# The end of attention, reordered: late denominators on TensorE, per-tile finish, early projection, early load

**Trace summary.** One profiled execution on the slowest core, in us unless ns is written; L12 is line 12 of the kernel. 1 busy time (PEld: TensorE's weight loads), 2 busy tenths in 40 slices (PEclk: granted clock), 3 DMA queues, 4 the chain that ended last, 5 costly groups with the idle time before them and its releaser, 6 DMA issues. The chain is left out here.

```text
span 3236.7 us, 45667 instructions
## 1 busy us (share of the span) xinstructions
PE 3108.0 (96%) x16824; PEld 2008.9 (62%) x16824; DVE 2109.0 (65%) x3825; ACT 1611.1 (50%) x3268; POOL 2053.7 (63%) x924
## 2 busy tenths in 40 slices
PE   6998999999999999999999999994999999999997
PEld 5775444544554544544545545532898899899996
DVE  6887788787788788788788787832332333333355
ACT  3441466566656556656566565661443343243343
POOL 2543699899899899899899899894011111111136
PEclk9997899999999999999999999996999999999998
DMA  4665432001001022111011101002324333333366
GB/s 128 207 208 166 144 140 99 13 24 47 24 24 50 21 56 60 30 34 47 17 34 43 37 17 42 24 21 81 115 65 104 72 94 74 71 94 72 77 199 231
DMA packets 132833, 251.45 MB, mean 78 GB/s; under 512 B 30603, under 2 KB 35723, under 8 KB 130085
## 3 DMA queue, kind: packets, MB, share of 16 engines
q1 hardware_dynamic: 113744, 207.61, 20.1%
q0 software_dynamic: 17440, 40.32, 6.0%
q10 hardware_dynamic: 1461, 1.11, 0.1%
HBM read 133.06 MB, written 118.62 MB: 78 GB/s over the span
## 5 line engine op out<-in xcount | busy, mean ns | idle before, releaser
L1257 DVE TENSOR_REDUCE home_mxp<-p_ps_a 128x1 f32<-128x512 f32 x2021 | 1253.6, 680 | 267.9 <-PE p_ps_a L1456 265.4
L1176 ACT ACTIVATE p_PR<-p_ps_b 128x512 f32<-128x512 f32 x2048 | 1061.5, 604 | 645.5 <-PE p_ps_b L1470 627.8
L1037 POOL TENSOR_TENSOR p_PP<-p_PP,p_PR 128x2048 f32<-128x2048 f32 x223 | 1022.8, 4587 | 57.5 <-ACT p_PR L1176 36.3
L1456 PE MATMUL p_ps_a<-home_K,home_Q 96*128 96x512 f32 x2021 | 805.2, 429 | 8.1 <-PEq L58 4.8
L1470 PE MATMUL p_ps_b<-home_Q,home_K 98*128 98x512 f32 x2048 | 788.0, 425 | 7.0 <-ACT p_PR L1176 6.8
L1033 POOL TENSOR_TENSOR p_PP<-p_PR 128x2048 f32<-128x2048 f32 x127 | 583.3, 4593 | 79.3 <-ACT p_PR L1176 75.3
L1456 PEld LDWEIGHTS p_ps_a<-home_K,home_Q 96*128 96x128 f32 x2021 | 381.1, 192 | 331.2 <-DVE home_mxp L1257 211.6
L1470 PEld LDWEIGHTS p_ps_b<-home_Q,home_K 98*128 98x128 f32 x2048 | 384.8, 190 | 309.0 <-ACT p_PR L1176 238.7
L1815 POOL DMA_INDIRECT pairs_d<-p_YE,p_token x70 | 108.0, 1544 | 728.1 <-DVE p_YE L2112 668.0
L1480 PE MATMUL p_ps_pv<-p_PR,p_VS 128*32 128x512 f32 x4096 | 514.7, 603 | 0.0
L1933 ACT ACTIVATE p_hf<-p_ps_h 128x384 f32<-128x384 f32 (+1 forms) x256 | 112.0, 438 | 528.8 <-PE p_ps_h L85 521.9
(11 more groups left out here) (213 smaller groups left out, 3315.0 us busy)
## 6 DMA issues: line engine op xcount, KB each, us to landing
weights_w_raw<-in_L_ffn_w SPq DMA_DIRECT2D x16, 2048.0 KB, 8.7
xe_d<-p_SR SPq DMA_DIRECT2D x20, 1056.0 KB, 10.6
home_Q<-qh_d SPq DMA_DIRECT2D x64, 256.0 KB, 3.8
weights_w_raw<-pairs_d SPq DMA_DIRECT2D x16, 1024.0 KB, 7.6
p_XE<-xe_d SPq DMA_DIRECT2D x16, 792.0 KB, 4.8
pairs_d<-p_SR SPq DMA_DIRECT2D x10, 1024.0 KB, 6.3
p_XE<-xe_d SPq DMA_DIRECT2D x16, 528.0 KB, 3.7
p_X<-in_x SPq DMA_DIRECT2D x8, 1024.0 KB, 7.9
```

The source lines that it names most:

```text
L1037: nc.gpsimd.tensor_tensor(PP[:, buf, :, :], PP[:, buf, :, :], PR[:, tile_at(u, tile), :, :], ALU.add).then_inc(add_made, 1)
L1176: nc.scalar.activation(PR[:, tile_at(u, kt), j, :], ps_b[:, n % BK, :], ACT.Exp, scale=SCALE).then_inc(ex_made, 1)
L1257: nc.vector.reduce_max(mxp[:, a // (S // CH), a % (S // CH):a % (S // CH) + 1], ps_a[:, bank, :], AXX).then_inc(a_read, 1)
L1456: nc.tensor.matmul(ps_a[:, bank, :], QS[u % QK][0:96, j, t * P:(t + 1) * P], KS[u % KV][0:96, kb * CH:(kb + 1) * CH], start=True, stop=Tru ...
```

**Old kernel.**

- time of the kernel, median: 3234.61 us
- the profiled execution's own time, and its span in the trace: 3238.44 us, 3236.7 us
- busy share of the span: TensorE, VectorE, ScalarE, GpSimd: 96%, 65%, 50%, 63%
- last exponential of attention ends: 2190.00 us
- TensorE's granted clock, 2185 to 2190, 2196 to 2202, 2202 to 2206, 2211.7 to 2215.3 us: 1.00, 0.52, 1.00, 0.50
- the eight last sends issued, median time to landing: 2248.72 to 2258.80 us, 2.3 us
- a small GpSimd operation just after VectorE's split of weights ended: 0.20 us
- first matmul of the experts: 2269.18 us

**Task.**

```
scores = einsum('bhqd,bhkd->bhqk', q, k) / sqrt(32)
attn   = softmax(scores);  out = einsum('bhqk,bhkd->bhqd', attn, v)
src    = rmsnorm(x + out @ ow + ob, norm1_w)          # 4096 tokens x 512
probs  = sigmoid(src @ gate_w); sel = top_k(probs, 2)  # 8 experts
# each expert takes up to 1280 rows, in order of the tokens:
h = gelu(padded_x[e] @ w1[e]);  y = h @ w2[e]
result = rmsnorm(src + weighted sum of the two experts' rows, norm2_w)
```

**Modification.** The late tiles' denominators of the last unit (groups 3 and 4, `DIRECT = 3`) are taken by TensorE from each tile's exponentials, without GpSimd's sums. Inversion, product, and high and low part are done for each tile of 128 tokens. The output projection of the three other key heads is begun ahead (two token tiles before the last key tile, two behind it), and the last head's part is added when it is there; the fourth token tile's sum lies in a bank of `ps_b`. The SyncE queue loads the first two blocks of expert 0's rows within the attention block, into a buffer placed over the attention's memory. VectorE's split of expert 0's first weights waits for GpSimd's last routing operation.

```diff
@@ -754,6 +754,7 @@
     assert D_LATE == 1 and min(GROUPS[-1]) >= KT - V_LATE
     ADDS = sorted((tiles[k], n, k) for n, tiles in enumerate(GROUPS) for k in range(1, len(tiles)))
     MULTI = [n for n, tiles in enumerate(GROUPS) if len(tiles) > 1]
+    DIRECT = 3
     GROUP_OF = {t: n for n, tiles in enumerate(GROUPS) for t in tiles}
     assert len(MULTI) % 2 == 0 and sum("".join(BASE).count(x) for x in "D") == NS
 
@@ -881,6 +882,10 @@
 
             eng.sem_inc(gate_sem, 1)
 
+        def last_home(t):
+
+            return ps_b[:, 0, :] if t == TT - 1 else ps_a[:, (TAIL + t) % AK, :]
+
         def unit(c, g):
             return KV * c + g
 
@@ -982,8 +987,13 @@
             store_src(NC - 1)
             for sem in (src_st, y_in):
                 sp.wait_ge(sem, 16 * NC)
+            sp.wait_ge(zero_st, 16 * (NZ + 2))
+            sp.wait_ge(den_mm, NS * NU)
+            sp.wait_ge(pv_mm, KT * NU)
             sp.wait_ge(sent, 16 * 2 * TT * NC)
-            sp.wait_ge(zero_st, 16 * (NZ + 2))
+            gate(sp)
+            for b in range(2):
+                kept.load_block(sp, 0, b)
 
         @block.gpsimd
         def _(pool):
@@ -1119,9 +1129,8 @@
             def body(c, first=False, last=False):
                 for g in range(KV):
                     for n in range(len(ADDS)):
-                        if last and g == KV - 1 and ADDS[n][1] == NS - 1:
-                            continue
-                        add(unit(c, g), n, first and g == 0)
+                        if not (last and g == KV - 1 and ADDS[n][1] >= DIRECT):
+                            add(unit(c, g), n, first and g == 0)
                         if first:
                             continue
                         if (g, n) == POWER_AT:
@@ -1186,6 +1195,12 @@
 
                 act.wait_ge(att_made, u + 1)
                 nc.scalar.activation(at_hi[:, g, :], ps_den[:], ACT.Copy).then_inc(ath_made, 1)
+
+            def high_part(t):
+
+                cols = slice(t * P, (t + 1) * P)
+                act.wait_ge(att_made, NU + t)
+                nc.scalar.activation(at_hi[:, KV - 1, cols], pvs[:, cols], ACT.Copy).then_inc(ath_made, 1)
 
             def squares(c, t, projected):
                 act.wait_ge(a_read, projected)
@@ -1236,7 +1251,8 @@
                 body(c)
             body(NC - 1)
             values_out(NU)
-            high(NU - 1, KV - 1)
+            for t in range(TT):
+                high_part(t)
             for t in range(TT):
                 squares(NC - 1, t, TAIL + t + 1)
             sigmoid_exp(NC - 1)
@@ -1289,13 +1305,26 @@
                 dve.wait_ge(ath_made, u + 1)
                 nc.vector.tensor_tensor(at_lo[:, g, :], ps_den[:], f32(at_hi[:, g, :]), ALU.subtract).then_inc(atl_made, 1)
 
-            def project_out(c, t, at):
+            def attend_part(t):
+
+                cols = slice(t * P, (t + 1) * P)
+                dve.wait_ge(inverted, TT * (NU - 1) + t + 1)
+                dve.wait_ge(pvs_made, NU)
+                nc.vector.tensor_tensor(pvs[:, cols], pvs[:, cols], ps_den[:, cols], ALU.mult).then_inc(att_made, 1)
+
+            def low_part(t):
+                cols = slice(t * P, (t + 1) * P)
+                dve.wait_ge(att_made, NU + t)
+                dve.wait_ge(ath_made, NU + t)
+                nc.vector.tensor_tensor(at_lo[:, KV - 1, cols], pvs[:, cols], f32(at_hi[:, KV - 1, cols]), ALU.subtract).then_inc(atl_made, 1)
+
+            def project_out(c, t, at, home=None):
 
                 count, bank = at
                 dve.wait_ge(a_mm, count + 1)
                 if t == 0:
                     dve.wait_ge(y_in, 16 * c + 16)
-                nc.vector.tensor_tensor(SR[:, c % 2, t, 0:D], ps_a[:, bank, :], SR[:, c % 2, t, 0:D], ALU.add).then_inc(a_read, 1)
+                nc.vector.tensor_tensor(SR[:, c % 2, t, 0:D], ps_a[:, bank, :] if home is None else home, SR[:, c % 2, t, 0:D], ALU.add).then_inc(a_read, 1)
 
             def normalise(c, t):
                 dve.wait_ge(rstd_made, c + t + 1)
@@ -1419,13 +1448,15 @@
             for c in range(1, NC - 1):
                 body(c)
             body(NC - 1, last=True)
-            for part in range(TT):
-                invert(NU - 1, part)
-            attend(NU - 1)
-            low(NU - 1, KV - 1)
             for t in range(TT + 1):
                 if t < TT:
-                    project_out(NC - 1, t, (TAIL + t, (TAIL + t) % AK))
+                    invert(NU - 1, t)
+                    attend_part(t)
+                if t > 0:
+                    low_part(t - 1)
+            for t in range(TT + 1):
+                if t < TT:
+                    project_out(NC - 1, t, (TAIL + t, (TAIL + t) % AK), last_home(t))
                 if t > 0:
                     normalise(NC - 1, t - 1)
             for t in range(TT):
@@ -1436,6 +1467,7 @@
             invert_sums(NC - 1)
             ranks_out(NC - 1, (TAIL + 2 * TT + 2, (TAIL + 2 * TT + 2) % AK))
             sum_chosen(NC - 1)
+            dve.wait_ge(placed, PLACED * NC)
             for k in range(DK):
                 dve.wait_ge(kept.w1h_made, k + 1)
                 nc.vector.tensor_tensor(kept.w1l[:, k, :], kept.w1_raw[:, k, :], f32(kept.w1h[:, k, :]), ALU.subtract).then_inc(kept.w1l_made, 1)
@@ -1499,8 +1531,26 @@
 
                 for j in range(G):
                     last = nc.tensor.matmul(ps_den[HD * j:HD * (j + 1), :], ones[:, 0:HD], PR[:, tile_at(u, kt), j, :], start=False, stop=(kt == KT - 1))
-                if kt == KT - 1:
+                if kt == GROUPS[GROUP_OF[kt]][-1]:
                     last.then_inc(den_mm, 1)
+
+            def project_begun(t):
+
+                if t < TT - 1:
+                    take((TAIL + t, (TAIL + t) % AK))
+                else:
+                    pe.wait_ge(ex_made, NSC * NU)
+                if t == 0:
+                    pe.wait_ge(atl_made, NU - 1)
+                for g in range(KV - 1):
+                    toks = slice(t * P, (t + 1) * P)
+                    mm3(nc, last_home(t), at_hi[:, g, toks], at_lo[:, g, toks], ow_hi[:, g, :], ow_lo[:, g, :], g == 0, False)
+
+            def project_ended(t):
+                pe.wait_ge(atl_made, NU + t)
+                toks = slice(t * P, (t + 1) * P)
+                g = KV - 1
+                mm3(nc, last_home(t), at_hi[:, g, toks], at_lo[:, g, toks], ow_hi[:, g, :], ow_lo[:, g, :], False, True).then_inc(a_mm, 1)
 
             def project_out(c, t, at):
                 bank = take(at)
@@ -1571,6 +1621,8 @@
                                         if not (first and g == 0):
                                             pe.wait_ge(pvs_made, u)
                                     values(u, g, values_at - KT)
+                                    if last and g == KV - 1 and GROUP_OF[values_at - KT] >= DIRECT:
+                                        tile_denominators(u, values_at - KT)
                                 values_at += 1
                             elif what == "D":
                                 if sums_at < NS:
@@ -1579,7 +1631,8 @@
                                 else:
                                     if sums_at == NS and not (first and g == 0):
                                         pe.wait_ge(atl_made, u)
-                                    denominators(u, sums_at - NS)
+                                    if not (last and g == KV - 1 and sums_at - NS >= DIRECT):
+                                        denominators(u, sums_at - NS)
                                 sums_at += 1
                             elif at is None:
                                 continue
@@ -1616,11 +1669,15 @@
                 body(c)
             body(NC - 1, last=True)
             for kt in range(KT - V_LATE, KT):
+                if kt == KT - 1:
+                    project_begun(0)
+                    project_begun(1)
                 values(NU - 1, KV - 1, kt)
-                if kt in GROUPS[-1]:
-                    tile_denominators(NU - 1, kt)
+                tile_denominators(NU - 1, kt)
+            project_begun(2)
+            project_begun(3)
             for t in range(TT):
-                project_out(NC - 1, t, (TAIL + t, (TAIL + t) % AK))
+                project_ended(t)
             for t in range(TT):
                 rows_transposed(NC - 1, t, (TAIL + TT + t, (TAIL + TT + t) % AK))
             logits(NC - 1, (TAIL + 2 * TT, (TAIL + 2 * TT) % AK), TAIL + 2 * TT)
@@ -1631,17 +1688,21 @@
 
 
 
+BLOCKS = [3, 3, 2, 2]
+STARTS = [sum(BLOCKS[:b]) for b in range(len(BLOCKS))]
+
+
 def phase_experts(nc, xe_d, w1, w2, kept, pairs, out_rows, norm2):
 
 
-    TILES = [3, 3, 2, 2]
+    TILES = BLOCKS
     NB = len(TILES)
...
@@ -2211,11 +2266,19 @@
 
 
 
+AHEAD = 24768
+
+
 class Kept:
 
 
 
-    def __init__(self, nc, s):
+    def __init__(self, nc, s, xe_d):
+        with Scope(nc, "first") as home:
+            home.sb("before", [P, AHEAD])
+            self.XE = home.sb("XE", [P, 2, max(BLOCKS), DX])
```

(28 more changed lines are left out.)

**After the run.** New time over old: 0.9943, so faster.

The changed kernel took 3216.98 us (median of 5 runs, 3213.42 to 3219.08), the kernel before 3234.61 us (5 runs on the same chip, 3232.96 to 3236.96). The ratio is 0.9943, with a 95% interval from 0.9933 to 0.9954: 17.6 us faster. The profiled execution of the changed kernel took 3213.42 us and has a span of 3211.7 us.

What follows compares the result with a forecast made beforehand. TensorE was taken as the bound only in parts: the last unit ends in an unoverlapped chain through all engines. Gains of 1 + 9 + 3 - 1 + 2.5, about 14.5 us, gave 3220 us, range 3213 to 3229.

Steps and rivals of the forecast that it cites:

- 17 us more on 3220: Tail's denominators, values and projections on TensorE, 17 us, double at half rate; with sends slowed more, the kernel takes 3236 us.
- The denominators: End of last unit: 8.3 us new work against 6.99 us wait and 1.94 us denominator; denominators end perhaps 1 us earlier.
- Behind the denominators: From denominators to last normalisation: first add some 5 us after them, then VectorE about 1.4 us a tile; 9 us gained.
- a finishing quarter: Last quarter of a token tile's projection on TensorE, left after the three begun ahead; takes 0.7 us.
- The split of the weights: VectorE's split, delayed behind GpSimd's small operations, frees four of them, 3 us; running beside the sends may give back 1 us.
- The load: First expert's rows, whose load waited for the next block, are loaded from this one; gains 2.5 us.
- The way to the other side: Strongest counter-case: TensorE runs the tail at half rate, its 17 us of work double and sends slow more; 3236 us.

**Why the prediction was right, and where its account was wrong.**

**The main cause.** The kernel became 17.6 us faster between the late key tiles of attention's last unit and the first expert. The largest single part is that TensorE no longer waits for GpSimd's sum of tiles 9 to 12 before the last denominators. With that sum put back and everything else as changed, the last normalisation came 7.2 us later behind the product with the values of tile 9 (42.29 against 35.09 us), TensorE stood idle for 7.04 us, and the kernel took 3224.9 us beside 3236.02 us for the kernel before: 11.1 us of gain are left of 17.6. In the changed kernel that stretch, from the values of tile 9 to the last normalisation, is itself 11.1 us shorter than before (46.19 to 35.09 us); the other 3.9 us of it come from the projection ahead and the finish (inversion, product, high and low part) per token tile together. Behind it 2.3 us come from the delayed split of weights and 4.1 us from the early load.

**The time.** Forecast were 3220 us, 3213 to 3229; measured were 3216.98 us. Every term had the right sign, and their sum was 3 us short (14.5 us of 17.45 that the traces show). Two of its figures are loosely rounded: four operations at 1.11 instead of 0.20 us are 3.6 us and not 3, and 17 us more on 3220 are 3237 us and not 3236.

**The denominators: forecast 1 us sooner, measured 2.84 us.** The forecast set 8.3 us of new work against 6.99 us of wait and one denominator at half rate. It left out that the matmuls next to it behind the wait were at half rate too, though a row said 1.94 us for work that takes 1.03. With the sum put back the time from the last scores to the next matmul grew by 7.11 us, and the same matmuls behind that took another 2.69 us; new are 2.61 us of denominators ahead of the last scores and 4.4 us of projection ahead.

**Behind the denominators: forecast 9 us, measured 8.26 us.** The first addition of a projected tile comes 6.01 us behind the denominators (forecast 5) and the last 4.66 us after it. VectorE's finish in four pieces takes 6.03 us and holds it until then; the forecast had counted only TensorE's matmuls there (4.2 us, and 0.7 us for a finishing quarter).

**The step that failed is the account.** The forecast put 1 us on the denominators without GpSimd's sum, and 9 us behind them, on the early projection and the per-tile finish ("the gain comes behind them"). But the 4.4 us of projection that stand ahead of the last tile are work that was moved, not removed: counted against the denominators, they made these look nearly free of gain and the rest look large. The time came out right all the same, since the sum over the stretch is the same wherever it is cut. Without any projection ahead the denominators ended 4.70 us sooner, what follows them took 5.19 us longer, and the last normalisation came 0.5 us later. With the last group finished in one piece it came 0.8 us later. With both taken away it came 1.9 us later in the trace, and an estimated 3.5 us later when a half-rate spell of 1.6 us that this one trace lacks is added. So each can stand in for the other, and they are worth about 3.5 to 3.9 us as a pair, not 9. Between two engines that follow one another, a forecast has to be made for the end of the stretch; an account cut at a point that the change itself moves says nothing on which part of the change is worth what.

**The split of the weights: forecast 3 us less 1 us for the sends beside it, measured 3.34 less 1.08 us.** With VectorE's wait taken out again GpSimd's four operations took 1.03 to 1.11 us again, with it 0.20 to 0.23 us, and the first two sends, 1.12 and 0.99 us without the wait, pay part of it back (1.35 and 1.84 us). The Trainium skill says in "SBUF — State Buffer", section "Who interferes with whom", that a VectorE instruction with two inputs in SBUF contends with a GpSimd instruction that reads SBUF. The trace agrees: the split has two such inputs, and GpSimd's operations beside it took some five times as long (1.11 against 0.20 us).

**The load: forecast 2.5 us, measured 4.09 us.** The forecast gave no working for its 2.5 us. The SyncE queue issued the load 2.41 us behind the start of the last send; in the experts' block of the kernel before it was 6.52 us. With the load put back there, 3.8 us were lost.

**The way to the other side** was that TensorE would run the new tail at half rate. It ran at full rate (a granted clock of 1.00) from tile 10 to the last finished projection, and was idle there for 0.30 us at most at a time. In the kernel before and the variants the first matmuls of this stretch behind each idle time of 2.81 to 7.04 us were at half rate. The Trainium skill says in "TensorE: Matmul & The Clock Gate", section "Part 1: The HAM clock gate", that an idle TensorE falls to half rate and activity releases it. These idle times agree with it.

**What to carry to other kernels.**

At the end of a stage, look for the engine that waits there for a helper that is fast enough everywhere else: here an addition that is hidden in the units before (TensorE is busy for 998 of the 1000 us from 1000 to 2000 us) cost 7 us in the last, and TensorE's own slower-looking way (products with ones for four tiles, 1.03 us each, in place of one for their sum) was the better one. Price an idle time of TensorE with the half rate of what follows it too, 2.7 us on top of 7.1 here. When two parts of a change fill the same gap, don't add their gains, and take the forecast to the end of the stretch; and let a block issue the next block's first load as soon as its data are written.

**What the runs showed of the hardware that was not expected.**

A half-rate spell without an idle time before it. In the kernel before and in the changed one the granted clock falls at tile 9 of the last unit, though TensorE was busy in 94% of the 5 us ahead. The changed kernel's windows there:

```profile
2170.82:2175.82 5.00, 4.69 (x18) 1.76 (x17) 0.00 (x0) 4.38 (x10) 4.84 (x2) 1.00 0.00 0
2175.82:2179.82 4.00, 4.00 (x22) 1.01 (x25) 0.00 (x0) 1.57 (x4) 3.08 (x4) 0.57 0.31 113
2179.82:2183.82 4.00, 4.00 (x44) 1.17 (x40) 0.00 (x0) 0.00 (x0) 2.22 (x3) 1.00 0.36 134
```

It costs some 1.6 us and stands in seven of the eight profiles. It wasn't there in the one profile of the kernel with neither early projection nor per-tile finish, whose matmuls up to that point are the same. What brings it on was not tried. It also shows the limit of such comparisons: two profiles of this kernel can differ by 1.6 us through such a spell alone, so smaller differences count only where both have it.

The sends beside VectorE's split were slowed only at first: the first two took 1.35 and 1.84 us (1.12 and 0.99 us with the split out of their way), and the third, which began at 2233.31, 0.98 us; the split ended at 2233.28.
